# Scores of two heads side by side, one bank of state sums, query copies on ScalarE, and three tiles re-laid by DMA through DRAM

## What was changed

Queries and keys are each projected to 64 channels per head, two heads stacked on 128 partitions; a head's scores contract over its 64 partitions, and the score matmuls of two heads alternate into three banks. The copy of queries and keys out of PSUM is made by ScalarE instead of VectorE. The chunks of the scan run over one half of the channels and then over the other, with one bank for the sum and one load of B and C rows per chunk; the freed bank is the third score bank. The three block transposes are replaced by a store to DRAM (issued by SyncE) and four reads of it in another order of rows (issued by ScalarE), each read a quarter of the partitions.

```diff
+        p_dram = nc.dram_tensor("proj_rows", [NP, P, NT * NE * DH], F32).ap()
+        v_dram = nc.dram_tensor("mixed_rows", [NP, 2, P, 32, DH], F32).ap()
+        a_dram = nc.dram_tensor("attn_rows", [NP, 2, P, 2, H * DH], F32).ap()
...
-        Y = [bank("Y0"), bank("Y1")]
-        S = [bank("S0"), bank("S1")]
+        Y = bank("Y")
+        S = [bank("S0"), bank("S1"), bank("S2")]
...
-                    if a[0] % 2 == 0:
-                        g = a[0] // 2
-                        rows = bc_dram[k, 2 * g:2 * g + 2, :]
-                        if g == 0:
-
-                            sp.wait_ge(s_dtx.sem, s_dtx.at(k, 1))
-                        else:
-                            sp.wait_ge(s_bm.sem, s_bm.at(k, 2 * (g - 1)))
-                        sp.dma_start(Bb[:, g % 2], grow(rows, 0, P)).then_inc(s_bb[g % 2].sem, 16)
-                        rows = bc_dram[k, NS + 2 * g:NS + 2 * g + 2, :]
-                        sp.wait_ge(s_cm.sem, s_cm.at(k, 2 * (g - 1)))
-                        sp.dma_start(Cb[:, g % 2], grow(rows, 0, P)).then_inc(s_cb[g % 2].sem, 16)
+                    c = a[0]
+                    g = c % (NCH // 2)
+                    rows = bc_dram[k, 2 * g:2 * g + 2, :]
+                    if c == 0:
+
+                        sp.wait_ge(s_dtx.sem, s_dtx.at(k, 1))
+                    else:
+                        sp.wait_ge(s_bm.sem, s_bm.at(k, c - 1))
+                    sp.dma_start(Bb[:, c % 2], grow(rows, 0, P)).then_inc(s_bb[c % 2].sem, 16)
+                    rows = bc_dram[k, NS + 2 * g:NS + 2 * g + 2, :]
+                    sp.wait_ge(s_cm.sem, s_cm.at(k, c - 1))
+                    sp.dma_start(Cb[:, c % 2], grow(rows, 0, P)).then_inc(s_cb[c % 2].sem, 16)
...
+                elif name == "keep":
+                    t = a[0]
+                    sp.wait_ge(s_ps.sem, s_ps.at(k, t + 1))
+                    sp.dma_start(p_dram[k, :, t * 512:(t + 1) * 512], psb[:, t * 512:(t + 1) * 512]).then_inc(s_pw.sem, 16)
+                elif name == "put":
+                    rc, s = a
+                    sp.wait_ge(s_v2.sem, s_v2.at(k, 2 * rc + s + 1))
+                    sp.dma_start(v_dram[k, s, :, 8 * rc:8 * rc + 8, :], V2[:, s, 8 * rc:8 * rc + 8, :]).then_inc(s_vw.sem, 16)
+                elif name == "store":
+                    s, part = a
+                    heads = slice(4 * part * DH, (4 * part + 4) * DH)
+                    sp.wait_ge(s_oa.sem, s_oa.at(k, 4 * s + part + 1))
+                    sp.dma_start(a_dram[k, s, :, :, heads], attn[:, :, :, :].rearrange("p b h d -> p b (h d)")[:, :, heads])\
+                        .then_inc(s_aw.sem, 16)
...
-                    m = c % 2
-                    if c < 2:
-                        pe.wait_ge(s_y1.sem, s_y1.at(k, m - 1))
+                    m, g = divmod(c, NCH // 2)
+                    if g == 0:
+                        pe.wait_ge(s_y1.sem, s_y1.at(k, m))
                     pe.wait_ge(s_cm.sem, s_cm.at(k, c + 1))
                     for j in range(2):
-                        last = nc.tensor.matmul(Y[m][:, :], ident, bx[:, c % 3, j, :], start=(c < 2 and j == 0),
-                                                stop=(c >= NCH - 2 and j == 1))
+                        last = nc.tensor.matmul(Y[:, :], ident, bx[:, c % 3, j, :], start=(g == 0 and j == 0),
+                                                stop=(g == NCH // 2 - 1 and j == 1))
...
-                s, h = divmod(2 * n, H)
+                s, a = divmod(n, H // 2)
                 if n == 0:
                     pe.wait_ge(s_hT2.sem, s_hT2.at(k, 1))
                 pe.wait_ge(s_qs.sem, s_qs.at(k, n))
-                for j in range(2):
-                    last = nc.tensor.matmul(Q[:, j * L:(j + 1) * L], m_qk[:, h + j, :], hT2[:, s * L:(s + 1) * L],
+                for j, w in enumerate((wq_t, wk_t)):
+                    last = nc.tensor.matmul(Q[:, j * L:(j + 1) * L], w[:, a, :], hT2[:, s * L:(s + 1) * L],
                                             start=True, stop=True)
                 last.then_inc(s_q.sem, 1)
 
-            def scores(k, i):
-                s = i // H
-                pe.wait_ge(s_qs.sem, s_qs.at(k, i // 2 + 1))
-                pe.wait_ge(s_ex.sem, s_ex.at(k, i - 1))
+            def scores(k, n):
+
+                pe.wait_ge(s_qs.sem, s_qs.at(k, n + 1))
+                pe.wait_ge(s_ex.sem, s_ex.at(k, 2 * n - 1 if n else 0))
                 for it in range(2):
-                    last = nc.tensor.matmul(S[i % 2][:, it * L:(it + 1) * L], qs[:, i // 2 % 2, i % 2, it * P:(it + 1) * P],
-                                            hT2[:, s * L:(s + 1) * L], start=True, stop=True)
-                last.then_inc(s_sc.sem, 1)
+                    for e in range(2):
+                        rows = slice(e * DH, (e + 1) * DH)
+                        last = nc.tensor.matmul(S[(2 * n + e) % 3][:, it * L:(it + 1) * L], qs[rows, n % 2, 0, it * P:(it + 1) * P],
+                                                qs[rows, n % 2, 1, :], start=True, stop=True)
+                        if it:
+                            last.then_inc(s_sc.sem, 1)
 
...
-                        if i + 2 < SLOTS:
-                            scores(k, i + 2)
+                        if i % 2 == 0 and i + 2 < SLOTS:
+                            scores(k, i // 2 + 1)
...
+                elif name == "refetch":
+                    act.wait_ge(s_pw.sem, s_pw.at(k, 64))
+                    act.wait_ge(s_vm.sem, s_vm.at(k, 0))
+                    if is_pair(k - 2):
+                        act.wait_ge(s_res.sem, s_res.at(k - 2, 2))
+                    rows = p_dram[k].rearrange("(q r) (g d) -> q g r d", q=4, d=DH)
+                    for q in range(4):
+                        act.dma_start(P2[32 * q:32 * q + 32, :, :], rows[q]).then_inc(s_p2.sem, 16)
+                elif name == "fetch":
+                    s = a[0]
+                    act.wait_ge(s_vw.sem, s_vw.at(k, 128))
+                    if is_pair(k - 1):
+                        act.wait_ge(s_pv.sem, s_pv.at(k - 1, H * (s + 1)))
+                    rows = v_dram[k, s].rearrange("(q g) r d -> q r g d", q=4)
+                    for q in range(4):
+                        act.dma_start(v[32 * q:32 * q + 32, s, :, :], rows[q]).then_inc(s_v[s].sem, 16)
+                elif name == "read":
+                    s = a[0]
+                    act.wait_ge(s_aw.sem, s_aw.at(k, 64 * (s + 1)))
+                    act.wait_ge(s_z.sem, s_z.at(k, 4 * s))
+                    rows = a_dram[k, s].rearrange("(q r) b (h d) -> q (b h) r d", q=4, d=DH)
+                    for q in range(4):
+                        act.dma_start(A2b[32 * q:32 * q + 32, :, :], rows[q]).then_inc(s_A2.sem, 16)
 
...
-                    last = nc.scalar.activation(Pm[:, i % 2, it, :], S[i % 2][:, it * L:(it + 1) * L], ACT.Exp,
+                    last = nc.scalar.activation(Pm[:, i % 2, it, :], S[i % 3][:, it * L:(it + 1) * L], ACT.Exp,
                                                 bias=nmax[:, i % 2, it:it + 1], accum_out=lsum[:, s, it, h:h + 1])
                 last.then_inc(s_ex.sem, 1)
+
+            def copy_q(k, n):
+                act.wait_ge(s_q.sem, s_q.at(k, n + 1))
+                act.wait_ge(s_sc.sem, s_sc.at(k, 2 * n - 2))
+                nc.scalar.activation(qs[:, n % 2, :, :].rearrange("p j t -> p (j t)"), Q[:, :], ACT.Copy).then_inc(s_qs.sem, 1)
 
...
+                        if i % 2 == 0 and i + 4 < SLOTS:
+                            copy_q(k, i // 2 + 2)
...
+                elif (stage, name) == ("M1", "half"):
+                    dve.wait_ge(s_nr.sem, s_nr.at(k, NCH // 2))
+                    dve.wait_ge(s_y0.sem, s_y0.at(k, 2))
+                    nc.vector.tensor_tensor(y[:, 0, :], y[:, 0, :], Y[:, :], ALU.add).then_inc(s_y1.sem, 1)
                 elif (stage, name) == ("M2", "gate"):
                     dve.wait_ge(s_nr.sem, s_nr.at(k, NCH))
                     dve.wait_ge(s_y0.sem, s_y0.at(k, 2))
-                    for m in range(HALF):
-                        nc.vector.tensor_tensor(y[:, m, :], y[:, m, :], Y[m][:, :], ALU.add).then_inc(s_y1.sem, 1)
+                    nc.vector.tensor_tensor(y[:, 1, :], y[:, 1, :], Y[:, :], ALU.add).then_inc(s_y1.sem, 1)
...
-                    dve.wait_ge(s_ps.sem, s_ps.at(k, 4))
                     dve.wait_ge(s_vm.sem, s_vm.at(k, 0))
-
-                    if is_pair(k - 2):
-                        dve.wait_ge(s_res.sem, s_res.at(k - 2, 2))
-                    nc.vector.transpose(P2[:, :, :].rearrange("p r d -> p d r"), psb.rearrange("p (g d) -> p d g", d=DH))\
-                        .then_inc(s_p2.sem, 1)
                     dve.wait_ge(s_mix.sem, s_mix.at(k, 1))
...
-                elif name == "turn":
-                    s = a[0]
-                    dve.wait_ge(s_oa.sem, s_oa.at(k, 4 * s + 4))
-                    dve.wait_ge(s_z.sem, s_z.at(k, 4 * s))
-                    nc.vector.transpose(A2b[:, :, :].rearrange("p r d -> p d r"),
```

(92 more changed lines are left out.)

18 lines of the change are left out of this document (5 added, 13 removed).

## What the kernel has to compute

```python
h = _layernorm(x) * (1 + ca) + sa
x = x + ga * ssm(h)
h = _layernorm(x) * (1 + cb) + sb
x = x + gb * attention(h)

# ssm, after projection, convolution and silu
dA = exp(dt * A); dBx = dt * B * xs            # per channel and state
h = dA_t * h + dBx_t;  y_t = sum_n h * C_t     # scan over time
out = (y + xs * D) * silu(res) @ W_out

# attention
v = einsum('bthe,bted->bhtd', mix_v, x @ Wv)   # mix_v: sigmoid of the two highest gates
scores = einsum('bhid,bhjd->bhij', (x @ Wq) * scale, x @ Wk)
attn = softmax(scores) @ v
res = einsum('bthe,bthd,efd->bthf', mask_o, attn, Wo)   # mask_o: the two chosen
```

## The kernel as it stood

| | before |
|---|---|
| median of 3 runs | 1858.88 us (1858.63 to 1863.72) |
| profiled execution, its own time | 1856.66 us |
| span of its profile | 1854.9 us |
| TensorE matmul, busy | 1484.3 us (80%) |
| TensorE weight load, busy | 1137.2 us (61%) |
| VectorE, busy | 1386.4 us (75%) |
| ScalarE, busy | 816.9 us (44%) |
| GpSimd, busy | 209.5 us (11%) |
| DMA | 84.76 MB, 13.8% of 16 engines on its main queue |
| granted TensorE clock, mean | 0.886 |
| last 174 us (heads of the last pair): TensorE, VectorE, ScalarE busy | 156.0, 66.7, 87.3 us |

### Its profile

One profiled execution on the slowest core, in us unless ns is written; L12 is line 12 of the kernel. 1 busy time (PEld: TensorE's weight loads), 2 busy tenths in 40 slices (PEclk: granted clock), 3 DMA queues, 4 the chain that ended last, 5 costly groups with the idle time before them and its releaser, 6 DMA issues.

```text
span 1854.9 us, 24410 instructions
## 1 busy us (share of the span) xinstructions
PE 1484.3 (80%) x8187; PEld 1137.2 (61%) x8187; DVE 1386.4 (75%) x1536; ACT 816.9 (44%) x1998; POOL 209.5 (11%) x68
## 2 busy tenths in 40 slices
PE   3356566878988889788977889788987889889997
PEld 2022243657766766667755767557766777778886
DVE  0399978898779886998769877898769777733542
ACT  1323213534545445444554445444554344535553
POOL 0000040003010210102000210102000210121000
PEclk9868668879988989899998989899998989989997
DMA  3131211211020210212011210201111210000000
GB/s 66 42 107 50 96 62 44 71 43 63 27 64 25 82 46 19 74 38 67 24 37 57 70 57 19 64 38 67 35 34 58 76 46 16 7 8 8 1 8 11
DMA packets 45098, 84.76 MB, mean 46 GB/s; under 512 B 6320, under 2 KB 27040, under 8 KB 44960
## 3 DMA queue, kind: packets, MB, share of 16 engines
q1 hardware_dynamic: 44960, 83.02, 13.8%
HBM read 78.27 MB, written 4.73 MB: 45 GB/s over the span
## 4 chain that ended last, share of the span: by engine, by line
PE 40%; DVE 27%; issue 24%; POOL 4%; ACT 2%; DMA 1%; DVEq 1%; SPq 1%; POOLq 0%; ACTq 0%
PE S L556 7%; PE Y L481 7%; PE O L579 5%; PE X L516 5%; POOL bd L1113 4%; DVE bx L930 4%; PE PT L565 3%; PE Q L547 3%; DVE bx L941 3%; PE X L535 2%; PE X L526 2%; DVE qs L1057 2%; DVE v L1051 2%; DVE bx L934 2%; DVE nmax L1062 2%
## 5 line engine op out<-in xcount | busy, mean ns | idle before, releaser
L1062 DVE TENSOR_REDUCE nmax<-S 128x2 f32<-128x512 f32 x256 | 174.7, 683 | 242.6 <-PE S L556 228.0
L556 PE MATMUL S<-hT,qs 128*128 128x256 f32 x1024 | 288.2, 407 | 69.2 <-DVE qs L1057 68.4
L579 PEld LDWEIGHTS O<-v,PTs 128*128 128x128 f32 x2048 | 278.6, 200 | 84.7 <-issue 65.3
L481 PE MATMUL Y<-bx,cst 128*128 128x512 f32 x512 | 290.4, 697 | 41.5 <-DVE bx L941 41.5
L757 ACT ACTIVATE Pm<-S,nmax 128x256 f32<-128x256 f32 x512 | 236.9, 470 | 182.5 <-DVE nmax L1062 180.7
L934 DVE TENSOR_TENSOR_SCAN bx<-dA,bx 128x1024 f32<-128x1024 f32 x128 | 303.1, 2368 | 13.1
L579 PE MATMUL O<-v,PTs 128*128 128x64 f32 x2048 | 270.7, 277 | 15.6 <-DVE v L1051 15.5
L556 PEld LDWEIGHTS S<-hT,qs 128*128 128x128 f32 x1024 | 187.5, 203 | 95.2 <-DVE qs L1057 75.6
L694 ACT ACTIVATE dA<-dt,a_neg 128x510 f32<-128x510 f32 x256 | 169.7, 715 | 94.7 <-DVE bx L934 94.5
L481 PEld LDWEIGHTS Y<-bx,cst 128*128 128x128 f32 x512 | 109.5, 224 | 165.7 <-issue 125.3
L516 PE MATMUL X<-P,bd 128*128 128x64 f32 x1024 | 152.1, 313 | 61.8 <-POOL bd L1113 59.3
(11 more groups left out here) (124 smaller groups left out, 1637.9 us busy)
## 6 DMA issues: line engine op xcount, KB each, us to landing
Bb<-bc_rows SPq DMA_DIRECT2D x64, 512.0 KB, 3.7
Cb<-bc_rows SPq DMA_DIRECT2D x64, 512.0 KB, 4.0
xa<-in_L_attn_x SPq DMA_DIRECT2D x8, 256.0 KB, 4.3
xb<-in_L_attn_x SPq DMA_DIRECT2D x8, 256.0 KB, 2.9
x_rows<-x SPq DMA_DIRECT2D x8, 256.0 KB, 2.0
xr<-x_rows SPq DMA_DIRECT2D x16, 128.0 KB, 3.1
out_x<-ob SPq DMA_DIRECT2D x16, 128.0 KB, 1.9
ga<-gate_rows SPq DMA_DIRECT2D x8, 128.0 KB, 3.3
```

The costliest lines, as they stand in the source:

```text
L481: last = nc.tensor.matmul(Y[m][:, :], ident, bx[:, c % 3, j, :], start=(c < 2 and j == 0), stop=(c >= NCH - 2 and j == 1))
L556: last = nc.tensor.matmul(S[i % 2][:, it * L:(it + 1) * L], qs[:, i // 2 % 2, i % 2, it * P:(it + 1) * P], hT2[:, s * L:(s + 1) * L], star ...
L579: last = nc.tensor.matmul(O[:, o:o + DH], PTs[:, i % 2, jt, it * P:(it + 1) * P], v[:, s, jt * H + h, :], start=(jt == 0), stop=(jt == 1))
L1062: nc.vector.tensor_reduce(nmax[:, i % 2, :], S[i % 2][:, :].rearrange("p (i j) -> p i j", i=2), AX.X, ALU.max, negate=True).then_inc(s_mx. ...
```

## Measured

Slower: a run takes 3.2% more time than it did.

The changed kernel takes 1922.08 us (1915.76 to 1924.71) against 1861.3 us in the same comparison; the ratio is 1.0319, 95% interval 1.0283 to 1.0355. It is slower by 3.2%, where 1700 us was forecast. All ratios here are taken over executions in the faster of the chip's two states; only one execution, of the kernel with ScalarE's copy half a head later (1859.69 us), fell in the slower.

The account below looks back on a forecast made before the run. TensorE and VectorE were taken to bound the kernel together; 10 us of idle and 18 us of matmuls, less some given back, made 20 us per pair, 160 us over eight pairs: 1700 us, range 1590 to 1830 us.

Parts of the forecast that it names:

- query copies move to ScalarE, which has room: Query copies, 87.2 us on VectorE, go to ScalarE, busy 99.5 of a steady 210 us, which was said to have room.
- VectorE would need 141 of 210 us, so TensorE alone sets the pace: VectorE, busy 171.8 of 210 us, loses copies and block transposes, 247.2 us together, and so stops bounding the kernel.
- 18 us of matmuls per pair go if two heads overlap: Score matmuls, 288.2 us, halve by 144 us if two heads' matmuls overlap; TensorE's steady 181 us become about 163.
- The DMA terms: Doubled B and C loads; 10 to 20 us per re-laid megabyte, 50 to 100 us of queue per pair, mostly hidden.
- The slower case of 1930 us: ScalarE held issuing transfers or VectorE awaiting B/C, 25 us per pair, no score overlap: about 1930 us; slower had 0.14.

## Looking back

### Why the forecast of 1700 us was wrong

**Main cause.** The query copy moved from VectorE to ScalarE, into the slot in which TensorE makes the projection. ScalarE's list is worked in order, so the next head's exp stood behind a copy that waited for the last matmuls of TensorE's slot. ScalarE waited 340.1 us there in all, and an exp began 3.8 us on average after the end of its row maximum, where it had been 1.4 us. That came back to TensorE, whose waits for ScalarE grew from 92 to 246 us. With the copy put back on VectorE, and all else as changed, the kernel takes 1808.39 us (0.9720 of before, where the changed kernel is 1.0319), and those waits are 140 us. With the copy still on ScalarE but half a head later the wait before it is 23.0 us and the time 1838.96 us (0.9872). So 4.3% hangs on the place of the copy, and another 1.5% on the engine that makes it, together with the place of the first two copies of each pair of sequences, which no run separated. The Trainium skill ("TensorE: Matmul & The Clock Gate", Part 3: Packing small matmuls — row/col tiling) says of TensorE that its weight loads can be pulled ahead of matmuls under way; no run here tests that. On ScalarE nothing was pulled ahead of the waiting copy: in the pair of slots shown with the profile after it worked on nothing for 4.9 us until the copy could start.

**The step that failed: "query copies move to ScalarE, which has room".** Room was read from a busy share, 99.5 of 210 us. What counted was what stands behind the copy in ScalarE's list and when its input comes. On VectorE the copy had stood one slot later and behind the row maximum, and waited 33.4 us; on ScalarE it waited 340.1 us. This step alone makes the difference between a slower and a faster kernel: with the copy back on VectorE the time lies inside the forecast range of 1590 to 1830 us, though still 108 us above 1700.

**"VectorE would need 141 of 210 us, so TensorE alone sets the pace."** VectorE fell from 1386.4 to 1168.4 us, 218 of the 247 us forecast (its scan instructions grew from 303.1 to 326.3 us), but relief of an engine pays only where it ends a wait. Re-laying the three tiles alone took the kernel before to 1777.05 us, minus 4.2%. In the changed kernel VectorE waited 504.3 us for scores, and the same re-laying added 1.4% (1893.27 us without it). What it costs is seen on ScalarE, which also issues the 160 reads, median 0.6 us each and up to 4.2 us. While it issued them it stood idle, 144 us in all in the changed kernel; without the re-laying such idle time is 6 us. The largest part stands before the copies of probabilities:

```profile
ACT PTs L825 <- issue: 67.4, 14, 10.7
```

TensorE's wait for those copies is 95.2 us with the re-laying and 33.0 us without. But the issuing costs ScalarE as much, 161 us, in the kernel that gained 4.2%, where that wait of TensorE grew from 16.2 to 56.0 us. So the price is there in both. What TensorE got for it differs: in the kernel before, the re-laying took 63 us from its waits that VectorE ends (194 to 131) and added 25 us to those that ScalarE ends (92 to 117); with the changed kernel's other parts it took 32 us (133 to 101) and added 53 us (194 to 246). That fits the two signs. No run issued the reads from elsewhere, so the part of the issuing in the 1.4% was not isolated.

**"18 us of matmuls per pair go if two heads overlap."** They overlap: 288.2 us busy before, 178.2 after, 110 us less where 144 us, half, was forecast. The Trainium skill ("TensorEngine Tiling (Array Packing)", Tiling Modes) says that tiles work independently, and the trace agrees: matmuls of the two halves start 6 to 7 ns apart. But the saving was taken as time, and TensorE gave it back. With re-laying, the new scan order and unpaired scores the kernel takes 1784.74 us; with paired scores 1808.39 us. The paired scores are busy 110.7 us less there and all other TensorE work 118.6 us more (1147.3 to 1265.9 us). The mean clock is 0.854 instead of 0.913 (0.854 to 0.871 and 0.900 to 0.913 over four executions of each), with TensorE at half clock for 376 instead of 191 us after the first 320 us. That more TensorE work raises the clock was shown by issuing every score matmul twice: 130.0 us more of them raised the time only from 1808 to 1863 us, the clock rose to 0.897, and the other matmuls took 53 us less. The Trainium skill ("TensorE: Matmul & The Clock Gate", Part 1: The HAM clock gate) has the same rule, that activity releases the throttle. Pairing, with its projections of queries and keys and its third score bank, costs 1.3% in all (0.9720 over 0.9597); how that splits into clock and waits is not settled.

**The DMA terms** were sized about right, and waiting for data did not matter: a 512 KB load of B landed in 4.8 instead of 3.7 us, the four reads of one re-laid megabyte took some 9 us (median) from the first issue to the last landing where 10 to 20 us were estimated, and VectorE waited 5.6 us in all for B. One state bank and 128 loads instead of 64 changed the ratio from 0.9577 to 0.9597, inside the intervals.

**The slower case of 1930 us**, ScalarE held by issuing or VectorE by B and C, with no overlap of scores, came near the measured time by another way than its own. The overlap came, VectorE was not held, and the whole re-laying cost only 1.4%. Its sum does not come out either: 25 us per pair over eight pairs is 200 us, which added to the time before gives about 2060 us. That it lies close to 1922 us is luck.

### What to carry to other kernels

Before moving an operation to an engine with a low busy share, look at what comes behind it in that engine's list and when its input is ready; place it a stage after its producer, so that it seldom waits (23.0 instead of 340.1 us here). Taking work from an engine pays where its wait is the last to end, as the same re-laying shows with minus 4.2% in one kernel and plus 1.4% in the other. Matmul time saved by packing can be worth less than it looks: here 110.7 us of it were gone again in the other matmuls, at a lower clock. Judge it by the granted clock and the span.

### What the hardware showed that was not expected

- Score matmuls of 64 rows overlapped whichever way they were ordered in the program: alternating between the halves they were busy 178.6 us, head by head 176.9 us. In the trace the two halves mostly start 6 to 7 ns apart in the first and 13 to 14 ns apart in the second. Whether the engine or the build brings them together was not told apart.
- More work for TensorE can cost little: 130.0 us of repeated matmuls added 55 us, while the mean clock rose from 0.854 to 0.897 and all other matmuls took 53 us less.
- Reads of 256-byte pieces through DRAM, five megabytes per pair of sequences on ScalarE's queue (166400 packets, 16.3% of the 16 engines' span in the changed kernel), can stand in for block transposes of 3.7 to 4.3 us each on VectorE: alone they made the kernel before 4.2% faster, although ScalarE stood idle for 161 us while it issued them.
